# Second low-rank weighting of three products in four on ScalarE and GpSimd, a unit later and in two buffers

**Trace summary.** One profiled execution on the slowest core, in us unless ns is written; L12 is line 12 of the kernel. 1 busy time (PEld: TensorE's weight loads), 2 busy tenths in 40 slices (PEclk: granted clock), 3 DMA queues, 4 the chain that ended last, 5 costly groups with the idle time before them and its releaser, 6 DMA issues. The chain is left out here.

```text
span 721.7 us, 11824 instructions
## 1 busy us (share of the span) xinstructions
PE 701.8 (97%) x3634; PEld 583.6 (81%) x3634; DVE 491.2 (68%) x1294; ACT 308.9 (43%) x917; POOL 353.5 (49%) x300
## 2 busy tenths in 40 slices
PE   8689999999999999999999999999999999999997
PEld 7577888888888888888888888888888887766675
DVE  6977766666666566667666666676666567679956
ACT  5642334343544342434343434343444335975431
POOL 1698534353546243536452425464434243577633
PEclk9999999999999999999999999999999999999999
DMA  8523111111111010101110111021101007000011
GB/s 302 177 87 89 45 31 30 31 44 30 45 45 44 30 29 30 44 29 44 44 53 21 29 30 44 29 52 47 48 16 30 1 1 199 1 1 1 0 59 58
DMA packets 19774, 35.50 MB, mean 49 GB/s; under 512 B 2651, under 2 KB 3931, under 8 KB 19731
## 3 DMA queue, kind: packets, MB, share of 16 engines
q1 hardware_dynamic: 19731, 35.01, 16.2%
HBM read 32.91 MB, written 2.10 MB: 49 GB/s over the span
## 5 line engine op out<-in xcount | busy, mean ns | idle before, releaser
L1258 POOL TENSOR_TENSOR pr<-pr,rc 128x512 f32<-128x512 f32 x64 | 66.6, 1041 | 293.9 <-DVE rc L1082 293.9
L764 ACT CAST pT_h<-ps 128x512 fp32r<-128x512 f32 x64 | 37.5, 585 | 240.9 <-PE ps L532 240.9
L1034 DVE TENSOR_TENSOR pT_l<-ps,pT_h 128x512 fp32r<-128x512 f32 x64 | 44.2, 691 | 104.7 <-ACT pT_h L764 104.6
L258 PE MATMUL ps<-wo_h,o_h 128*128 128x512 f32 x256 | 106.5, 416 | 1.2 <-DVE o_l L1046 1.0
L1229 POOL TENSOR_TENSOR qr<-qr,rot 128x512 f32<-128x512 f32 x80 | 102.6, 1290 | 9.9 <-DVE rot L988 9.9
L258 PE MATMUL ps<-xT_h,wq_h 128*128 128x512 f32 x256 | 104.1, 407 | 0.8 <-DVE rot L988 0.7
L804 ACT ACTIVATE pr<-pr,nmx 128x128 f32<-128x128 f32 x256 | 99.8, 393 | 11.8 <-DVE nmx L1063 11.8
L260 PE MATMUL ps<-xT_h,wq_l 128*128 128x512 f32 x256 | 100.4, 392 | 0.0
L260 PE MATMUL ps<-wo_h,o_l 128*128 128x512 f32 x256 | 100.2, 391 | 0.0
L259 PE MATMUL ps<-wo_l,o_h 128*128 128x512 f32 x256 | 100.2, 391 | 0.0
L259 PE MATMUL ps<-xT_l,wq_h 128*128 128x512 f32 x256 | 99.7, 389 | 0.0
(11 more groups left out here) (156 smaller groups left out, 1514.1 us busy)
## 6 DMA issues: line engine op xcount, KB each, us to landing
stg<-in_stream SPq DMA_DIRECT2D x96, 256.0 KB, 2.7
xres<-in_x SPq DMA_DIRECT2D x8, 256.0 KB, 7.2
out<-ost SPq DMA_DIRECT2D x7, 256.0 KB, 2.0
spm<-in_spmask SPq DMA_DIRECT2D x1, 1024.0 KB, 8.2
g_raw<-in_w1q SPq DMA_DIRECT2D x1, 688.0 KB, 4.6
g_raw<-in_w3q SPq DMA_DIRECT2D x1, 688.0 KB, 7.8
bg_raw<-in_bg_rows SPq DMA_DIRECT2D x1, 516.0 KB, 8.7
bu_raw<-in_bu_rows SPq DMA_DIRECT2D x1, 516.0 KB, 11.2
```

Source lines behind the costliest of these rows:

```text
L258: pe.matmul(dst, a_hi, b_hi, start=first, stop=False)
L1034: dve.tensor_tensor(pT_l[:], ps[:, 4, :], f(pT_h[:]), ALU.subtract).then_inc(pT_lod, 1)
L1258: pool.tensor_tensor(pr[:, n % 2], pr[:, n % 2], rc[:, n % 2, :].rearrange("p (h a) -> p h a", a=1) .to_broadcast([P, HG, P]), ALU.mult).t ...
```

**Timings so far.**

| what | before |
|---|---|
| median of 3 runs | 723.83 us (723.8 to 723.88) |
| profiled execution, its own time | 723.44 us |
| its span in the trace | 721.7 us |
| TensorE matmul busy | 701.8 us (97%) |
| VectorE busy | 491.2 us (68%) |
| ScalarE busy | 308.9 us (43%) |
| GpSimd busy | 353.5 us (49%) |
| feed-forward units, from the first product on | about 645 to 711 us |

**Computes.**

```python
def _qlora_linear(x, wq, A, B):          # LORA_SCALING = 1/2
    base = x @ jnp.tile(wq, (1, 4)).T
    return base + x @ A.T @ B.T * LORA_SCALING
gate = _silu(_qlora_linear(x, w1q, a1, b1))      # 512 -> 1376
up = _qlora_linear(x, w3q, a3, b3)
x = x + _qlora_linear(gate * up, w2q, a2, b2)    # 1376 -> 512
```

**Change tried.** In each group of four units, ScalarE makes the second weighting of three instead of two, save at the end of a half: VectorE keeps it for units 0, 4, 8, 10 and 11 of a half (before: 0, 2, 4, 6, 8, 10 and 11). ScalarE's weighting of a unit is queued behind the activation of the next unit, no longer behind its own. `prod` gets a second buffer, and ScalarE waits for the addition two before, not for the one before. VectorE's product waits for ScalarE's reading of its buffer in even units too.

```diff
--- before.py
+++ after.py
@@ -203,7 +203,7 @@
         bd_s = sb(r3, "bd_s", [STK, D], F32R)
 
         gs_l = sb(r3, "gs_l", [P, FT, HALF], F32R)
-        gap_3 = sb(r3, "gap_3", [P, 2 * 256])
+        prod_b = sb(r3, "prod_b", [P, HALF])
 
         gsum = sb(r3, "gsum", [P, FT, HALF])
         lsec = sb(r3, "lsec", [P, 2, HALF])
@@ -217,7 +217,8 @@
         r3.close()
         r2.close()
         r1.close()
-        del gap_a, gap_1, gap_2, gap_3
+        del gap_a, gap_1, gap_2
+        prods = [prod, prod_b]
 
 
         in_cst, in_b2, in_spm, in_mask = sem("in_cst"), sem("in_b2"), sem("in_spm"), sem("in_mask")
@@ -342,7 +343,7 @@
 
         def alone(i):
 
-            return i % 2 == 0 or i % UPS == UPS - 1
+            return i % 4 == 0 or i % UPS >= UPS - 2
 
         def weighed(i):
 
@@ -838,9 +839,9 @@
                 if i % UPS == 1:
                     dst = lsec[0:rows, hf, :]
                 else:
-                    if added(i - 1):
-                        act.wait_ge(l_pool, added(i - 1))
-                    dst = prod[0:rows, :]
+                    if added(i) > 2:
+                        act.wait_ge(l_pool, added(i) - 2)
+                    dst = prods[added(i) % 2][0:rows, :]
                 act.activation(dst, gate[0:rows, i % 2, :], ACT.Copy, scale=a2c[0:rows, t * 4 + j, 1:2])\
                    .then_inc(prodd, 1)
 
@@ -881,8 +882,8 @@
                 silu(i)
                 if i < 2:
                     norm_c(6 + i)
-                if not alone(i):
-                    weigh(i)
+                if i and not alone(i - 1):
+                    weigh(i - 1)
                 if i == UPS:
                     take_lora(0)
                 if i == 1:
@@ -1118,6 +1119,8 @@
                     dve.wait_ge(gsd, 3 * (i // 4) + max(j - 2, 0))
                     if j % 2:
                         dve.wait_ge(prodd, aside(i - 2))
+                    elif i >= 6:
+                        dve.wait_ge(prodd, aside(i - 4))
                 dve.tensor_tensor(gated_tile(i), ps[0:rows, 2 + i % 2, :], sil[0:rows, i % 2, :], ALU.mult)\
                    .then_inc(gated, 1)
 
@@ -1316,7 +1319,7 @@
                 pool.wait_ge(prodd, aside(i))
                 if added(i - 1):
                     pool.wait_ge(l_pool, added(i - 1))
-                pool.tensor_tensor(lsec[0:rows, hf, :], lsec[0:rows, hf, :], prod[0:rows, :],
+                pool.tensor_tensor(lsec[0:rows, hf, :], lsec[0:rows, hf, :], prods[added(i) % 2][0:rows, :],
                                    ALU.add).then_inc(l_pool, 1)
 
             LATE = 2 * UPS - 3
```

**After the run.** The edit hardly moved the run time (+0.27%).

| | before | after |
|---|---|---|
| median of 9 runs each | 723.69 us (723.28 to 724.34) | 725.65 us (724.94 to 726.57) |
| ratio | | 1.0027, 95% interval 1.0016 to 1.0037 |
| profiled execution, its own time | 723.44 us | 725.02 us |
| its span | 721.7 us | 722.8 us |
| VectorE, ScalarE, GpSimd busy | 491.2, 308.9, 353.5 us | 486.9, 311.2, 358.4 us |

The change makes the kernel slower by 0.27%, about 2 us. The moment at which the feed-forward stage begins differs from execution to execution (645.46 us in the profile before, 644.87 after), so the stage itself is compared, in three stretches cut at starts that every kernel has: the first activation, that of unit 8, that of unit 18, and the sum of the low-rank rows at the end (L608 before, L609 after). First the windows view of the kernel before, then of the kernel after.

A forecast was written before the change was run, and what follows sets the result against it. The prediction took TensorE to set the pace in the last stretch, with new additions in in-order queues delaying it: 723.8 + 0.5 (first half) + 1.2 (second half) = 725.5 us, range 723.7 to 726.8.

The forecast's parts named there:

- TensorE sets the pace, and VectorE's relief brings next to nothing: Last stretch: TensorE busy nearly throughout, waiting 1.4 us for VectorE's product; relieved units not those waited for, so almost no gain.
- The strongest way to the other side: Whole kernel: slack swallows the new additions and VectorE's relief removes three waits of 1.4 us, giving 722.4 us.
- First half: the cast and the next activation come 1.3 us later, and 0.5 us of it reaches TensorE: Early first half: a 1.29 us lsec addition before the third gsum addition delays cast and activation 1.3 us, TensorE about 0.5.
- Last stretch: two additions ahead, the activation 1.5 us late, 1.2 us in the end: Second half: two new-placed additions delay the second slice's cast, holding the activation of 702.50 about 1.5 us; 1.2 us after slack.
- The sum, 725.5 us: Whole kernel: 723.8 + 0.5 + 1.2 = 725.5 us; chance of slower by over 0.2% 0.58.
- less some slack: Second half, GpSimd's queue: two additions of 1.29 us reduced by an unsized slack, making the activation about 1.5 us late.

**Why the prediction was right, and where its sizes were off.**

The main cause: additions to lsec that GpSimd now makes ahead of additions to gsum, those of units 2 and 18 by their place in its queue, that of unit 17 because ScalarE makes its weighting late. ScalarE's cast of gsum waits for the additions to gsum, the next activations wait behind the cast, then VectorE's products, then TensorE. With the additions of units 2 and 18 put behind the next unit's addition to gsum, unit 17's weighting made early, as before, and the same work on the same engines, the kernel took 723.79 us, ratio 1.0000 (0.9991 to 1.0009) to the kernel before, against 1.0027 (1.0016 to 1.0037) for the change.

- *TensorE sets the pace, and VectorE's relief brings next to nothing.* The size held, its reason did not quite. The forecast said that TensorE waited for none of the relieved units. Its three old waits for VectorE's product (0.71, 0.37 and 0.29 us) are indeed all there after, but there was a fourth, which it did not count: before the change, unit 6's matmuls came just behind VectorE's product of unit 4, and that stood behind unit 2's second weighting. Without it the product starts 0.69 us earlier and unit 6's first matmul 0.15 us earlier. With the additions put back as above, the first stretch (first to ninth activation) was 19.56 us against 19.74 before the change, and the last (unit 18's activation to the last low-rank sum) 15.50 against 15.51: the relief is worth 0.18 us. The strongest way to the other side, in which the relief removes the three waits, for 722.4 us, did not come. The Trainium skill says ("Perfetto Trace Analysis", section "Optimizing Scalar/DVE Operations") that giving work of VectorE to ScalarE or GpSimd may make sense if VectorE is saturated; by that rule there was little to win here, and the trace agrees: VectorE was busy for 17.04 of 19.74 us in the first stretch and 13.62 of 15.51 in the last, while the profile counted TensorE as busy throughout.
- *First half: the cast and the next activation come 1.3 us later, and 0.5 us of it reaches TensorE.* The first number was too large: measured from the first activation, the cast came at 10.92 us instead of 9.85, so 1.07 later. GpSimd needed 5.22 us for the three additions to gsum with the new one among them, where the three had taken 4.15 us before the change, so part of the new addition's 1.3 us was won back. What reached the stage's length was 0.52 us (19.74 to 20.26), with a new wait of TensorE of 0.42 us. The addition's place cost more than that: with the other two additions already put back, moving unit 2's behind unit 3's addition to gsum as well shortened the stretch from 20.25 to 19.56 us, by 0.69. VectorE's relief gave 0.18 us of it back, which the forecast had counted as nothing.
- *Last stretch: two additions ahead, the activation 1.5 us late, 1.2 us in the end.* The activation of unit 21 came 6.88 us after that of unit 18 instead of 5.59: 1.29 us late, not 1.5. The stretch grew from 15.51 to 16.77, 1.26 us: nearly all that the activation lost reached the end, where the forecast had counted 0.3 us of slack behind it. Lateness and slack had both been sized too large, and the two errors nearly cancelled.
- *The sum, 725.5 us.* Measured 725.65. Against 1.7 us forecast, the stage gained 1.78 us in the profiles, and the medians moved by 1.96 us. The path was the forecast one; that the sum came so near is in part luck, since in both places the delay, and the part of it that is absorbed, were forecast too large.

What the prediction did not see is how the two late additions work together. It counted two of 1.29 us "less some slack", without a price for one. With the change's order on ScalarE but the weightings shared out as before, only unit 17's addition is late; the kernel took 724.13 us and its last stretch 15.72 us, 0.21 longer than before. With the change's sharing but each weighting behind its own activation, only unit 18's is in the way; the kernel took 724.17 us and its last stretch 15.69 us, 0.18 longer. Both together cost 1.26. The traces explain it with two pieces of slack that are used up once. The first stands in GpSimd's queue before the change, as idle time ahead of unit 19's addition to gsum:

```profile
700.18 1.29 POOL L1331 TENSOR_TENSOR gsum<-gsum,gate 128x512 f32<-128x512 f32 x1 [0.59 <-DVE gate L1121]
```

Counted from unit 18's activation, GpSimd finished gsum of unit 19 at 4.56 us before the change, at 5.26 and 5.22 with one addition in the way, at 6.32 with both: one alone delays it by only 0.70 or 0.66 us, since it fills the 0.59 us, and both by 1.76. Then about 0.47 us more is absorbed before ScalarE's activation of unit 21 moves; before the change this activation waited 0.37 us for TensorE after the cast. It was late by 0.23, 0.18 and 1.29 us in the three kernels, and the stretch longer by 0.21, 0.18 and 1.26.

With unit 17's weighting early again and unit 18's addition behind unit 19's to gsum, but unit 2's left in front, the kernel took 724.38 us; its last stretch was 15.51 us and its first still 20.25, so the two losses are independent of each other. Ratios of the three kernels with a part of the change undone (1.0004, 1.0006, 1.0006) are not clear of 1 by their intervals, so their order among each other rests on the stretches in the traces, one execution each, not on the times.

Not tried: a kernel that relieves VectorE where TensorE still waits, at units 12, 15 and 16. The product behind the longest of these waits (0.71 us, at unit 15) starts only after VectorE has idled 0.28 us for ScalarE's activation, so less work on VectorE alone may not shorten that one.

**What to carry to other kernels.**

An engine with much of its time free (GpSimd: 49% busy over the whole kernel, 9.33 of 15.51 us in the last stretch before) can still delay everything, if new work is queued in front of the one result that another engine waits for: look at what the engine's next instructions release, not at its share. Put additions that nobody waits for behind those that feed the chain; here that, with one weighting made early again, turned 1.0027 into 1.0000 with the same work. And price late instructions together, not one by one: slack of 0.59 and 0.47 us hid all but 0.2 us of either addition of 1.29 us alone, but of the second one over 1 us came through.

**What the runs showed of the hardware.**

VectorE's last split (gs_l from gsum and gs_h, both in SBUF) takes 1.12 us after the change, where the others take 0.68 or 0.69. GpSimd's last addition to lsec runs at that moment, until 712.21 us. The timelines of VectorE and of GpSimd in the kernel after:

```profile
706.25 0.68 DVE L1147 TENSOR_TENSOR gs_l<-gsum,gs_h 128x512 fp32r<-128x512 f32 x1
...
711.64 1.12 DVE L1147 TENSOR_TENSOR gs_l<-gsum,gs_h 88x512 fp32r<-88x512 f32 x1
```

```profile
659.03 1.65 POOL L1334 TENSOR_TENSOR gsum<-gsum,gate 128x512 f32<-128x512 f32 x1 [2.02 <-DVE ps L1141]
...
710.92 1.29 POOL L1322 TENSOR_TENSOR lsec<-lsec,prod 88x512 f32<-88x512 f32 x1
```

The split ends 0.55 us after GpSimd's addition does, as if it had been held until then; and the addition at 659.03, beside a split of VectorE that begins at 658.86, takes 1.65 us instead of about 1.28. The same held before the change (1.11 us for the last split, again ending 0.55 us after GpSimd's addition), so it explains no difference. The Trainium skill ("SBUF — State Buffer", section "SBUF: two separate sides") says that a VectorE instruction with two SBUF inputs and a GpSimd instruction that reads SBUF share a port pair, which the one that starts first holds for its whole length; the trace agrees, by 1.12 against 0.68 us where GpSimd started first and 1.65 against 1.28 us where VectorE did.

The start of the program varies more than the effect that was measured: the profiled executions began the feed-forward stage between 644.87 and 648.43 us, 3.56 us apart. In the first 54 us of the latest one, the kernel with only the additions of units 17 and 18 put back, TensorE's granted clock was 0.91 of its full 2.4 GHz on average, a mean with stretches at the lower level of 1.2 GHz; it was 1.00 in that of the kernel before, which began the stage at 645.46. TensorE was busy for 45.48 and 44.12 of the 54 us. The windows of the first 54 us, of the kernel with those two additions put back, then of the kernel before:

```profile
0.00:54.00 54.00, 45.48 (x197) 36.38 (x198) 40.80 (x80) 28.67 (x50) 28.67 (x30) 0.91 0.61 189
```

```profile
0.00:54.00 54.00, 44.12 (x210) 35.57 (x211) 41.59 (x84) 29.76 (x51) 31.27 (x33) 1.00 0.58 189
```

That the clock made the late start is not shown: from 18 to 36 us it was 0.91 on average in the kernel after, too, and that began the stage earliest of all. So a change late in a kernel is better read from stretches of its own stage than from the spans of two profiles.
